# Four gated blocks of attention and feed-forward on one core: the third attention's first instructions, and a gate's transposes, in another order

## Chip, cores and metric

The kernel runs on one core of a Trainium2 chip. The metric is the device time of one execution in microseconds, the median of repeated runs. The core's engines work through queues of their own, in the order in which the program was written, and meet at semaphores: PE (TensorE, matrix products and transposes; PEld is its weight load), DVE (VectorE), ACT (ScalarE), POOL (GpSimd) and SP, which here only issues DMAs.

## The reference, cut to what matters

`x` has 2 batches of 512 rows of 128 numbers; a context has 2 x 154 keys of 96 numbers. Four blocks follow each other, each an attention over the context and a feed-forward part, both added to `x` behind a gate:

```python
for n in range(4):
    x = x + tanh(g_xattn[n]) * attention_n(layernorm(x), ctx_768)
    x = x + tanh(g_ffn[n]) * ffn_n(layernorm(x))
```

The change lies in the third block (n = 2). Its attention has 4 heads of 32, its feed-forward part is a mixture of experts, 2 shared and 16 routed, of which each row takes 4:

```python
# attention 2
qp, kp, vp = q @ Wq.T, kv @ Wk.T, kv @ Wv.T          # 4 heads of 32
attn = softmax(qh @ kh.T * 32 ** -0.5)
out = merge(attn @ vh) @ Wo.T + bo
# ffn 2
probs = softmax(xt @ router_w.T)
topk_p, topk_i = top_k(probs, 4)
gate = zeros_like(probs).at[rows, topk_i].add(topk_p)
shared = einsum('tse,she->th', gelu(up_s), shared_down)
routed = einsum('tre,rhe->th', gelu(up_r) * gate[:, :, None], routed_down)
```

## The kernel before

`x` stays on the chip as 8 tiles of 128 rows (X); tiles 0 to 3 are the first batch, 4 to 7 the second. Everything is float32, so a product goes through PE in two passes and shows as two matmuls. The whole program is one list of calls for each engine, written out by hand: `attention(layers, eng, kind, first, last)` is called once for every engine (`kind` is "pe", "act", "dve" or "pool") with the same steps i, and what it calls in a step, and in which order, is the order in that engine's queue. No scheduler changes it. Waits are on semaphores that count what is done.

**The third attention** is `attention([2], ...)` from step -1 on, one tile for each step. In step i:

- `prepare` brings later tiles: DVE's layer statistics of tile i+5 (`dve_a_stats`, L211 and L213), POOL's root of the variance and the output bias (`pool_a`, L217, L219, L711), DVE's normalized tile i+4 (`dve_a_apply`, L223, xn, which waits for POOL's root), PE's transpose of tile i+3 (`pe_xT`, L768) and ACT's copy of it (`act_xT`, L782, xT). The first four tiles come from the stage before.
- PE computes the scores of tile i (`pe_scores`, L628), the query product of tile i+2 (`pe_q`, L798), the transposes of tile i-2's probabilities (`pe_turn`, L678, L679) and the values of tile i-3 (`pe_pv`, L698, L699). A query product waits until ACT has copied the queries of the tile before it, because both use one place in PSUM.
- DVE takes the negative row maximum of tile i (`dve_max`, L638, nm) when the scores are there, and normalizes tile i-1 (`dve_norm`, L661, L665, L666).
- ACT computes the exponentials of tile i in two halves (`act_exp`, L653), waiting for the maximum, and between them copies the transposed probabilities of tile i-2 (`act_pt`, L685) and the queries of tile i+2 (`act_q`, L815, qT).

X is brought up to date at L717. **The mixture** (`pe_f2`, `act_f2`, `dve_f2`) works in 18 steps n, nine blocks of experts for each batch, two experts in a block; the first block of each nine is the shared pair. PE's up product of step n+2 (L1574), ACT's Gelu (L1616), DVE's weighing by the gate (`weigh`, L1637), PE's down product of step n (L1587). After the down product, `f2_side(eng, kind, n)` puts side work into a step. For the second batch's gate that is: the router's logits in step 3 (L1034), DVE's softmax and top four in step 4 (`dve_gate2b`, to L1486, RW), and then `pe_rt(eng, 3)` with four transposes of RW (L1050) and `act_rt(eng, 3)`, which copies them to RT (L1057).

RT goes a long way from there. SP waits for it, writes it to memory (`sp_rows`, L1068), waits for that write, and then reads it back row by row, each row spread over the 64 partitions of an expert (`sp_spread`, L1079): two spreads for each step of the second batch, 16 in all, in the tiles called VOM in the profile. The weighing of step 10 is the first that needs them.

Of the kernel before, what the change touches and what calls it, by code (L numbers as in the profile page):

```python
# [29 lines left out]
TILES = B * SEQ // P  # L30
# [48 lines left out]
def build(nc, x, w128, w96, rows, mask, cf32, cbf, out):  # L79
# [531 lines left out]
    def sview(u):  # L611
        return [bank[2 * (u % 2) + i] for i in range(2)]

    def pe_scores(pe, l, t, g):
        u = UNIT0[l] + UNITS[l] * t + g
        a = TILES * l + t
        pe.wait_ge(S["exps"], u + 1)
        if g == 0:
            pe.wait_ge(S["q_sb"] if l >= 2 else S["xt_sb"], (a + 1) if l < 2 else (a - 2 * TILES + 1))
            if t == 0:  # L620
                pe.wait_ge(S["g_sb"], KV0[l + 1])
                if l == 1:
                    pe.wait_ge(S["mask_ready"], 1)
        lhs = (qT if l >= 2 else xT)[:, t % 2, :]
        for i in range(2):
            dst = sview(u)[i][:, 0:2 * KEYS]
            h = 4 * g + 2 * i
            mm = pe.matmul(dst, lhs, G[l % 2][:, t // TPB, h:h + 2, :], start=True, stop=(l != 1))  # L628
            if l == 1:
                mm = pe.matmul(dst, identb, maskb[:, t % TPB, :].unsqueeze(1).to_broadcast([P, 2, KEYS]),  # L630
                               start=False, stop=True)
        mm.then_inc(S["scores"], 1)

    def dve_max(dve, l, t, g):
        u = UNIT0[l] + UNITS[l] * t + g
        dve.wait_ge(S["scores"], u + 1)
        dve.wait_ge(S["exps"], u + 1)
        last = dve.tensor_reduce((nmr if l == 1 else nm)[:, u % 2, :].rearrange("p (i h) -> p i h", i=2),  # L638
                                 psum[:, 2 * (u % 2):2 * (u % 2) + 2, 0:2 * KEYS].rearrange("p i (h k) -> p i h k", h=2), AX.X, ALU.max, negate=True)
        if l == 1:  # L640
            last.then_inc(S["rawmax"], 1)
            dve.wait_ge(S["rawmax"], u - UNIT0[1] + 1)
            last = dve.tensor_scalar(nm[:, u % 2, :], nmr[:, u % 2, :], MASKED_ROW, None, ALU.min)  # L643
        last.then_inc(S["negmax"], 1)
# [139 lines left out]
    def qbank(l, t):  # L784

        return bank[5][:, P:2 * P] if l == 2 and t >= 2 else bank[6][:, 0:P]
# [13 lines left out]
    def act_q(act, l, t):  # L800
        if l < 2:
            return
        q = TILES * (l - 2) + t
        act.wait_ge(S["q_psum"], q + 1)
        if l == 3:
            act.wait_ge(S["scores"], UNIT0[3])
            if t >= 2:
                act.wait_ge(S["sr_psum"], t - 1)
        elif q >= 2:
            act.wait_ge(S["scores"], UNIT0[l] + UNITS[l] * (t - 1))  # L810
        src = qbank(l, t)
        if l == 3:
            act.activation(qT[:, t % 2, :], src, ACT.Identity, bias=bq_s[:, :], scale=SCALE[l]).then_inc(S["q_sb"], 1)
        else:
            act.activation(qT[:, t % 2, :], src, ACT.Copy, scale=SCALE[l]).then_inc(S["q_sb"], 1)  # L815
# [4 lines left out]
    def prepare(eng, kind, layers, i):  # L820

        per = UNITS[layers[0]]
        for p in ([i % 4] if per == 4 else (3, 2, 1, 0)):
            at, tile = divmod(i // 4 + 1 if per == 4 else i + 5 - p, TILES)
            if 0 <= at < len(layers):
                l = layers[at]
                if kind == "dve" and (l, p, tile) != (2, 1, 3):
                    (dve_a_stats, dve_a_apply, dve_a_apply2, nothing)[p](eng, l, tile)
                if kind == "pool" and p == 0:
                    pool_a(eng, l, tile)  # L830
                if l == 2 and p == 3 and tile >= 2:
                    continue
                if kind == "pe":
                    ((nothing, nothing, nothing, pe_xT) if l == 1 else (nothing, nothing, pe_xT, pe_q))[p](eng, l, tile)
                if kind == "act":
                    ((nothing, nothing, nothing, act_xT) if l == 1 else (nothing, nothing, act_xT, act_q))[p](eng, l, tile)

    def attention(layers, eng, kind, first, last):


        us = [(l, t, g) for l in layers for t in range(TILES) for g in range(UNITS[l])]
        n = len(us)
        per = UNITS[layers[0]]
        for i in range(first, n + last):
            if kind != "dve":
                prepare(eng, kind, layers, i)
                for at, l in enumerate(layers):
                    ahead(eng, kind, l, i - at * TILES * per)
                    gate(eng, kind, l, 0, i - at * TILES * per)
            if kind == "pe":  # L850
                if 0 <= i < n:
                    pe_scores(eng, *us[i])
                if layers == [2] and 2 <= i + 2 < TILES:
                    pe_q(eng, 2, i + 2)
                if 2 <= i < n + 2:
                    pe_turn(eng, *us[i - 2])
                if 3 <= i < n + 3:
                    pe_pv(eng, *us[i - 3])
            if kind == "act":
                if i == n - 1:  # L860
                    act_pt(eng, *us[i - 2])
                if 0 <= i < n:
                    act_exp(eng, *us[i], half=0)
                if 2 <= i < n + 2 and i != n - 1:
                    act_pt(eng, *us[i - 2])
                if layers == [2] and 2 <= i + 2 < TILES:
                    act_q(eng, 2, i + 2)
                if 0 <= i < n:
                    act_exp(eng, *us[i], half=1)
            if kind == "dve":  # L870
                if 4 <= i < n + 4 and us[i - 4][2] == per - 1:
                    dve_xupd(eng, *us[i - 4][0:2])
                prepare(eng, kind, layers, i)
                for at, l in enumerate(layers):
                    ahead(eng, kind, l, i - at * TILES * per)
                if 0 <= i < n:
                    dve_max(eng, *us[i])
                if 1 <= i < n + 1:
                    dve_norm(eng, *us[i - 1])
                for at, l in enumerate(layers):  # L880
                    gate(eng, kind, l, 0, i - at * TILES * per)
                if layers[0] == 0 and n + 1 <= i <= n + 2:
                    for r in range(2):
                        dve_f1_weigh(eng, 2 * (i - n - 1) + r)
# [34 lines left out]
    def ahead(eng, kind, l, i):  # L919

        per = UNITS[l]

        def tile(at):
            return tile_at(l, i, at)
        if kind == "dve" and tile(0) is not None:
            dve_f_stats(eng, l, tile(0))
        if kind == "pool" and tile(0) is not None:
            pool_f_ln(eng, l, tile(0))  # L930
        if kind == "dve" and tile(1) is not None:
            dve_f_apply(eng, l, tile(1))
            if l == 0:
                dve_f0_fp8(eng, tile(1))
        turn = tile([5, 3, 2, 2][l])
        if kind == "pe" and turn is not None:
            (pe_f0_turn if l == 0 else pe_y)(eng, l, turn)
        if kind == "act" and turn is not None:
            (act_f0 if l == 0 else act_y)(eng, l, turn)
        if l == 0 and tile(6) is not None:  # L940
            if kind == "pe":
                pe_f0(eng, tile(6))
            if kind == "dve":
                dve_f0_out(eng, tile(6))
        if l == 1:
            sim_norm(eng, kind, i)
# [583 lines left out]
    def f2_side(eng, kind, n):  # L1530
        if n < 3:
            if kind == "pe":
                pe_y(eng, 2, 5 + n)
            if kind == "act":
                act_y(eng, 2, 5 + n)
        if n == 0 and kind == "dve":
            dve_f_apply(eng, 2, 7)
        if n == 3:
            if kind == "pe":
                pe_logits(eng, 2, 1)  # L1540
            if kind == "dve":
                dve_gate2a(eng, 1)
            if kind == "act":
                act_gate2(eng, 1)
        if n == 4 and kind == "dve":
            dve_gate2b(eng, 1, 0)
            dve_gate2b(eng, 1, 1)
        if n == 5:
            if kind == "pe":
                pe_rt(eng, 3)  # L1550
            if kind == "act":
                act_rt(eng, 3)
        first3(eng, kind, *divmod(n, NUP))
# [755 lines left out]
```

## Time and profile before

| | us |
|---|---|
| median of 3 runs | 470.68 (470.51 to 471.21) |
| the profiled execution | 470.98 |
| its span, first to last instruction | 469.2 |
| PE busy | 454.3 (97%) |
| DVE busy | 338.0 (72%) |
| ACT busy | 260.5 (56%) |
| POOL busy | 108.4 (23%) |

The profile is of one execution. A busy PE is no PE at its peak, but the gaps in it are real waits. The third attention begins with its first scores at 323.2 us and ends at about 352.5; the mixture follows, and its last down product ends at about 392.8. A row of the timeline gives the start, the duration (of all that it sums, if there is an xN), the engine, the line, and in brackets how long the engine had been idle before and which engine, tile and line released it.

### The profile page before, as it was taken

How to read it: one execution, taken by the hardware profiler on the slowest of the kernel's cores; microseconds unless marked ns; L12 is line 12 of the kernel's file. 1: busy time of each engine (PE TensorE's matmuls, PEld its weight loads, DVE VectorE, ACT ScalarE, POOL GpSimd, SP SyncE). 2: the span in 40 equal slices, each digit the busy share in tenths (PEclk: the TensorE clock that was granted, in tenths of full speed). 3: DMA queues.
4: the chain of work that ended last, by engine and by line, in shares of the span. 5: the costliest groups of instructions: out<-in, count | busy, mean ns of one | idle time of the engine just before them, and what ended most of it. 6: DMA issues, size and time to landing. Idle time of an engine off the chain costs nothing.

```text
span 469.2 us, 11179 instructions
## 1 busy us (share of the span) xinstructions
PE 454.3 (97%) x3997; PEld 360.9 (77%) x4000; DVE 338.0 (72%) x927; ACT 260.5 (56%) x915; POOL 108.4 (23%) x232
## 2 busy tenths in 40 slices
PE   8999999999999999999999999998999899999996
PEld 4666688888887888887799989696887665666675
DVE  1465788888889888879777553667887657677764
ACT  3545788877777777776840121413875434343452
POOL 1000112111221422231020000207235521153542
PEclk9999999999999999999999999999999999999999
DMA  8930400000000000000243742150003240000000
GB/s 210 281 138 4 179 1 2 1 1 3 2 1 1 1 2 1 1 2 1 78 168 124 257 143 92 37 174 14 3 1 86 71 143 0 3 3 3 2 25 24
DMA packets 15030, 26.82 MB, mean 57 GB/s; under 512 B 2464, under 2 KB 5504, under 8 KB 14592
## 3 DMA queue, kind: packets, MB, share of 16 engines
q1 hardware_dynamic: 14576, 25.81, 17.7%
q8 instruction: 32, 0.52, 0.5%
q10 hardware_dynamic: 400, 0.31, 0.2%
q14 instruction: 22, 0.18, 0.1%
HBM read 25.45 MB, written 0.66 MB: 56 GB/s over the span
## 4 chain that ended last, share of the span: by engine, by line
PE 87%; DVE 8%; ACT 3%; issue 2%; POOL 0%; DVEq 0%; ACTq 0%
PE psum L628 14%; PE psum L698 12%; PE psum L1242 9%; PE psum L678 6%; PE psum L1684 5%; PE psum L1830 3%; PE psum L1574 3%; PE psum L699 3%; PE psum L1587 3%; PE psum L322 3%; PE psum L1434 2%; PE psum L297 2%; PE psum L1781 2%; PE psum L302 2%; PE psum L336 2%
## 5 line engine op out<-in xcount | busy, mean ns | idle before, releaser
L653 ACT ACTIVATE E<-psum,nm 128x154 f32<-128x154 f32 x288 | 110.1, 394 | 47.8 <-DVE nm L643 24.3
L628 PE MATMUL psum<-G,xT 128*128 128x308 f32 x256 | 82.5, 428 | 0.0
L698 PE MATMUL psum<-VOM,PT 128*128 128x128 f32 x576 | 76.4, 275 | 0.5 <-DVE X L717 0.4
L698 PEld LDWEIGHTS psum<-VOM,PT 128*128 128x128 f32 x576 | 70.0, 192 | 1.0 <-DVE X L717 1.0
L653 ACT ACTIVATION_READ_ACCUMULATOR E<-psum,nm 128x1 f32 x288 | 60.2, 209 | 0.0
L685 ACT ACTIVATE PT<-psum 128x640 f32<-128x640 f32 x72 | 50.6, 703 | 2.3 <-PE psum L679 2.2
L665 DVE TENSOR_TENSOR NM<-E,rr 128x512 f32<-128x512 f32 x72 | 50.0, 694 | 2.5
L628 PEld LDWEIGHTS psum<-G,xT 128*128 128x128 f32 x256 | 41.8, 191 | 10.3 <-issue 5.6
L678 PEld LDWEIGHTS psum<-cf_sb,NM 128*128 128x128 f32 x288 | 33.9, 141 | 18.8 <-issue 8.9
L678 PE MATMUL psum<-cf_sb,NM 128*128 128x128 f32 x288 | 43.8, 275 | 3.1 <-ACT PT L685 1.7
L1242 PE MATMUL psum<-w_sb 128*128 128x192 f32 x256 | 43.9, 326 | 0.0
L1242 PEld LDWEIGHTS psum<-w_sb 128*128 128x128 f32 x256 | 41.4, 189 | 0.1
L217 POOL TENSOR_SCALAR ve<-mv 128x1 f32<-128x1 f32 x40 | 9.1, 229 | 137.2 <-DVE mv L213 136.5
L638 DVE TENSOR_REDUCE nm<-psum 128x4 f32<-128x616 f32 x40 | 31.9, 796 | 9.8 <-PE psum L628 9.0
L1692 DVE TENSOR_REDUCE nm<-psum 128x6 f32<-128x924 f32 (+1 forms) x24 | 24.3, 1014 | 14.2 <-PE psum L1684 14.1
L638 DVE TENSOR_REDUCE nmr<-psum 128x4 f32<-128x616 f32 x32 | 25.5, 797 | 10.5 <-PE psum L630 9.9
L239 POOL TENSOR_SCALAR vef<-mvf 128x1 f32<-128x1 f32 x32 | 6.5, 202 | 112.3 <-DVE mvf L234 111.9
L1264 DVE TENSOR_TENSOR w_sb<-YT,VOM 128x512 f32<-128x512 f32 x32 | 21.7, 695 | 14.0 <-PE psum L1242 13.0
L699 PE MATMUL psum<-VOR,PT 128*128 128x128 f32 x144 | 27.8, 275 | 0.0
L1587 PEld LDWEIGHTS psum<-w_sb 128*128 128x128 f32 x144 | 18.7, 191 | 8.1 <-issue 7.0
L1801 ACT ACTIVATE VOM<-psum 128x1024 f32<-128x1024 f32 x16 | 15.5, 1022 | 14.8 <-PE psum L1783 14.8
L1684 PE MATMUL psum<-G,qT 64*128 64x462 f32 (+1 forms) x96 | 23.0, 557 | 0.2 <-DVE nm L1692 0.2
(281 smaller groups left out, 879.7 us busy)
## 6 DMA issues: line engine op xcount, KB each, us to landing
VOM<-r_rows SPq DMA_DIRECT2D x32, 256.0 KB, 3.7
VOM<-r_rows SPq DMA_DIRECT2D x58, 128.0 KB, 3.0
w_sb<-in_w SPq DMA_DIRECT2D x1, 2056.0 KB, 7.3
w_sb<-in_w SPq DMA_DIRECT2D x1, 1610.0 KB, 12.3
w_sb<-in_w SPq DMA_DIRECT2D x1, 1024.0 KB, 11.3
w_sb<-in_w SPq DMA_DIRECT2D x5, 192.0 KB, 7.7
w_sb<-in_w SPq DMA_DIRECT2D x3, 256.0 KB, 7.5
X<-in_x SPq DMA_DIRECT2D x1, 512.0 KB, 13.4
```

What stands on the lines that cost most here:

```text
L628: mm = pe.matmul(dst, lhs, G[l % 2][:, t // TPB, h:h + 2, :], start=True, stop=(l != 1))
L638: last = dve.tensor_reduce((nmr if l == 1 else nm)[:, u % 2, :].rearrange("p (i h) -> p i h", i=2), psum[:, 2 * (u % 2):2 * (u % 2) + 2, 0 ...
L653: a = act.activation(E[:, u % 2, j, 0:KEYS], sview(u)[j // 2][:, (j % 2) * KEYS:(j % 2 + 1) * KEYS], ACT.Exp, bias=nm[:, u % 2, j:j + 1], ...
L665: dve.tensor_tensor(NM[:, u % 2, :, :], E[:, u % 2, :, 0:P], r.to_broadcast([P, 4, P]), ALU.mult)
L678: pe.transpose(bank[4][:, j * P:(j + 1) * P], NM[:, u % 2, j, :], ident)
L685: act.activation(PT[:, u % 2, :, :], psum[:, 4:6, :].rearrange("p b q -> p (b q)")[:, 0:5 * P].rearrange("p (j q) -> p j q", j=5), ACT.Cop ...
L698: pe.matmul(o, PT[:, u % 2, j, :], VOM[l % 2][:, t // TPB, 4 * g + j, :], start=(g == 0 and j == 0), stop=False)
L699: pe.matmul(o, PT[:, u % 2, 4, :], VOR[l % 2][:, t // TPB, g, :], start=False, stop=(g == UNITS[l] - 1)).then_inc(S["pv"], 1)
L1242: mm = pe.matmul(qkv_at(b)[:, i // 2, i % 2, :], weighted[r % 4][:, i * P:(i + 1) * P], w("qkv", 192, 192 * e), start=(e == 0 and i % 2 == ...
L1587: mm = pe.matmul(down_bank[b][:, i * C:(i + 1) * C], src[:, i * P:(i + 1) * P], w("down", 128, 128 * k), start=(k == 0 and i == 0), stop=( ...
L1684: mm = pe.matmul(bank[s3_bank(t, g) + i][:, 0:n * KEYS], qT[r, t % 3, :], K3[t // TPB][r, HEADS3[g], :], start=True, stop=True)
L1692: dve.tensor_reduce(dst, psum[:, at:at + 2, 0:n * KEYS].rearrange("p i (h k) -> p i h k", h=n), AX.X, ALU.max, negate=True).then_inc(S["ma ...
```

## The change

Three edits in `attention` hold for the third attention alone (`third`), one in `f2_side`:

- DVE takes the maximum of tile 0 ahead of the step's `prepare`, so ahead of the normalized tile 4 and the statistics of tile 5.
- PE computes the scores of tile 1 ahead of the step's `prepare`, so ahead of the transpose of tile 4.
- ACT copies the queries of tiles 2 and 3 ahead of the exponentials of tiles 0 and 1, not between their halves.
- In the mixture, the transposes of RW and the copy to RT stand behind step 6 instead of step 5.

```diff
+            third = layers == [2]
+            if kind == "pe" and third and i == 1:
+                pe_scores(eng, *us[i])
+            if kind == "dve" and third and i == 0:
+                dve_max(eng, *us[i])
             if kind != "dve":
                 prepare(eng, kind, layers, i)
...
             if kind == "pe":
-                if 0 <= i < n:
+                if 0 <= i < n and not (third and i == 1):
                     pe_scores(eng, *us[i])
...
             if kind == "act":
+                if third and 0 <= i < 2:
+                    act_q(eng, 2, i + 2)
                 if i == n - 1:
                     act_pt(eng, *us[i - 2])
                 if 0 <= i < n:
                     act_exp(eng, *us[i], half=0)
...
-                if layers == [2] and 2 <= i + 2 < TILES:
+                if third and 2 <= i < TILES - 2:
                     act_q(eng, 2, i + 2)
...
-                if 0 <= i < n:
+                if 0 <= i < n and not (third and i == 0):
                     dve_max(eng, *us[i])
...
-        if n == 5:
+        if n == 6:
             if kind == "pe":
                 pe_rt(eng, 3)
             if kind == "act":
```

The lines below the edits move down by up to eight in the changed kernel. DVE's queue at the start of the third attention, before; BN_STATS and BN_AGGR are the statistics (of tiles 4 and 5 in the first two pairs), TENSOR_SCALAR is the normalized tile, TENSOR_REDUCE the maximum:

```order
L211 BN_STATS st<-X 128x6 [waits xupd]
L213 BN_AGGR mv<-st 128x2 [waits stats]
L223 TENSOR_SCALAR xn<-X,mv,rstd 128x128 [waits rstds,xt_psum]
L211 BN_STATS st<-X 128x6 [waits xupd]
L213 BN_AGGR mv<-st 128x2 [waits stats]
L638 TENSOR_REDUCE nm<-psum 128x4 [waits exps,scores]
L223 TENSOR_SCALAR xn<-X,mv,rstd 128x128 [waits rstds,xt_psum]
```

and in the changed kernel:

```order
L211 BN_STATS st<-X 128x6 [waits xupd]
L213 BN_AGGR mv<-st 128x2 [waits stats]
L638 TENSOR_REDUCE nm<-psum 128x4 [waits exps,scores]
L223 TENSOR_SCALAR xn<-X,mv,rstd 128x128 [waits rstds,xt_psum]
L211 BN_STATS st<-X 128x6 [waits xupd]
L213 BN_AGGR mv<-st 128x2 [waits stats]
L223 TENSOR_SCALAR xn<-X,mv,rstd 128x128 [waits rstds,xt_psum]
```

The first maximum has moved from behind the statistics of tile 5 to ahead of the normalized tile 4.

PE's queue in the mixture, steps 5 to 7, before; the products 128x512 are up products (steps 7, 8 and 9), those with w_sb alone are down products (steps 5, 6 and 7), those with RW the gate's transposes:

```order
L1574 MATMUL psum<-YT,w_sb 128x512 [waits gelu_ready]
L1587 MATMUL psum<-w_sb 128x128 [waits ys_ready]
L1587 MATMUL psum<-w_sb 128x128 x3
L1050 MATMUL psum<-cf_sb,RW 16x128 [waits gate,rw]
L1050 MATMUL psum<-cf_sb,RW 16x128 x3
L1574 MATMUL psum<-YT,w_sb 128x512 [waits gelu_ready]
L1587 MATMUL psum<-w_sb 128x128 [waits ys_ready]
L1587 MATMUL psum<-w_sb 128x128 x3
L1574 MATMUL psum<-YT,w_sb 128x512 [waits y_sb,gelu_ready]
```

and in the changed kernel:

```order
L1582 MATMUL psum<-YT,w_sb 128x512 [waits gelu_ready]
L1595 MATMUL psum<-w_sb 128x128 [waits ys_ready]
L1595 MATMUL psum<-w_sb 128x128 x3
L1582 MATMUL psum<-YT,w_sb 128x512 [waits gelu_ready]
L1595 MATMUL psum<-w_sb 128x128 [waits ys_ready]
L1595 MATMUL psum<-w_sb 128x128 x3
L1058 MATMUL psum<-cf_sb,RW 16x128 [waits gate,rw]
L1058 MATMUL psum<-cf_sb,RW 16x128 x3
L1582 MATMUL psum<-YT,w_sb 128x512 [waits y_sb,gelu_ready]
```

The transposes have moved behind one more up product and one more down product.

## Rows read from the trace of the kernel before

**Rows 1.** The page, chain that ended last: shares of the span by engine.

```profile
PE 87%; DVE 8%; ACT 3%; issue 2%; POOL 0%; DVEq 0%; ACTq 0%
```

**Rows 2.** Busy time by window: stretch, length, engines' busy us (instructions), clock, DMA.

```profile
330.00:340.00 10.00, 9.33 (x69) 8.18 (x67) 8.51 (x24) 8.03 (x36) 2.58 (x7) 1.00 0.00 2
370.00:380.00 10.00, 10.00 (x60) 7.37 (x59) 4.59 (x9) 3.74 (x7) 2.00 (x4) 1.00 0.46 141
```

**Rows 3.** Timeline of the third attention's ramp, from the second maximum to q(5).

```profile
327.22 0.46 PE L798 MATMUL psum<-xT,w_sb 128*128 128x128 f32 x2 [0.83 <-issue]
...
327.89 0.18 DVE L661 RECIPROCAL rr<-rs 128x4 f32<-128x4 f32 x1
...
328.31 1.26 PE L628 MATMUL psum<-G,qT 128*128 128x308 f32 x4
...
329.47 0.18 DVE L213 BATCH_NORM_AGGREGATE mv<-st 128x2 f32<-128x6 f32 x1
...
329.61 0.80 DVE L638 TENSOR_REDUCE nm<-psum 128x4 f32<-128x616 f32 x1
...
330.45 0.39 ACT L653 ACTIVATE E<-psum,nm 128x154 f32<-128x154 f32 x1 [0.52 <-DVE nm L638]
...
331.78 0.28 ACT L815 ACTIVATE qT<-psum 128x128 f32<-128x128 f32 x1
...
332.16 0.46 PE L798 MATMUL psum<-xT,w_sb 128*128 128x128 f32 x2 [0.67 <-ACT qT L815]
```

**Rows 4.** Timeline of the mixture, the second gate's transposes and the work around them.

```profile
368.89 1.63 DVE L1637 TENSOR_TENSOR w_sb<-w_sb,VOM 128x512 f32<-128x512 f32 x2
...
368.93 0.60 PE L1050 MATMUL psum<-cf_sb,RW 128*16 128x128 f32 x4 [1.29 <-DVE RW L1486]
...
369.57 0.59 ACT L1057 ACTIVATE RT<-psum 16x512 f32<-16x512 f32 x1 [2.19 <-PE psum L1050]
...
369.80 0.19 PEld L1587 LDWEIGHTS psum<-w_sb 128*128 128x128 f32 x1 [0.24 <-DVE w_sb L1637]
...
370.23 1.05 PE L1587 MATMUL psum<-w_sb 128*128 128x128 f32 x8
...
371.12 1.02 PE L1574 MATMUL psum<-YT,w_sb 128*128 128x512 f32 x2
```

**Rows 5.** Timeline of the ramp's start: first scores, DVE's and POOL's rounds.

```profile
323.23 1.26 PE L628 MATMUL psum<-G,qT 128*128 128x308 f32 x4
...
324.61 0.35 DVE L223 TENSOR_SCALAR xn<-X,mv,rstd 128x128 f32<-128x128 f32 x1 [1.02 <-POOL rstd L219]
...
325.19 0.18 DVE L213 BATCH_NORM_AGGREGATE mv<-st 128x2 f32<-128x6 f32 x1
325.29 0.78 DVE L638 TENSOR_REDUCE nm<-psum 128x4 f32<-128x616 f32 x1
325.57 0.19 POOL L217 TENSOR_SCALAR ve<-mv 128x1 f32<-128x1 f32 x1
...
326.50 0.35 DVE L223 TENSOR_SCALAR xn<-X,mv,rstd 128x128 f32<-128x128 f32 x1 [0.44 <-POOL rstd L219]
...
327.18 0.78 DVE L638 TENSOR_REDUCE nm<-psum 128x4 f32<-128x616 f32 x1
```

**Rows 6.** SP's spreads, their landing, and the weighings and PE of steps 10 and 11.

```profile
371.76 1.08 SPq L1079 DMA_DIRECT2D VOM<-r_rows  x2
...
373.52 1.24 SPq L1079 DMA_DIRECT2D VOM<-r_rows  x2
...
375.49 0.68 DVE L1637 TENSOR_TENSOR w_sb<-w_sb,VOM 128x512 f32<-128x512 f32 x1
...
376.67 0.69 DVE L1637 TENSOR_TENSOR w_sb<-w_sb,VOM 128x512 f32<-128x512 f32 x1 [0.49 <-DMA VOM<-r_rows]
...
377.24 1.05 PE L1587 MATMUL psum<-w_sb 128*128 128x128 f32 x8
...
DMA to landing us min/median/max: 2.7/3.1/3.3
```

## The prediction

> **What bounds the kernel now.** I read the chain that ended last first: 87% of the span is PE [rows 1], so the reader looks for the stretches in which PE waits, and asks what comes late there. The change touches two. In the third attention's ramp the windows by ten microseconds [rows 2] show PE at 9.33 of 10 us between 330 and 340; the missing 0.67 us is one single wait, PE's query product of tile 5 at 332.16, which waits for ACT's copy of the queries of tile 4 [rows 3]. From there PE runs without a gap, so what moves that instruction moves all that follows. In the expert stage PE waits 1.29 us at 368.93 for the second gate's weights RW, and from 370 to 380 it is busy 10.00 of 10 us [rows 2, 4]: there too a delay goes to the end undiminished, since no later wait is set by anything but work that itself follows PE.
>
> In what follows max(k), exp(k), norm(k) are the maximum, the exponentials and the normalization of tile k of the third attention; xn(k) is DVE's normalized tile, q(k) PE's query product, qT(k) ACT's copy of it.
>
> **The ramp, first maximum ahead (DVE).** I follow the ramp back from q(5). q(5) at 332.16 waits for qT(4) at 331.78, which stands 1.33 us behind the start of exp(2) at 330.45, and that waited 0.52 us for max(2), which started at 329.61 [rows 3]. max(2) was ready from two sides at once: PE's scores ended at 328.31 + 1.26 = 329.57, and DVE's own statistics (329.47, followed 0.10 us later by the next instruction, as 325.19 is by 325.29) let it go at 329.57 too [rows 3, 5]. So DVE has no slack at max(2); whatever delays DVE before it delays q(5).
>
> Now DVE's queue. Before, DVE takes xn(4) at 324.61, the moment that POOL's reciprocal root arrives (it waited 1.02 us for it), then the statistics of tile 5, which end at 325.19 + 0.18 = 325.37; POOL's round for tile 5 begins at 325.57, and its result is used by xn(5) at 326.50, 1.13 us after the statistics. max(0), 325.29 to 326.07, lies inside this round and costs DVE nearly nothing [rows 5]. After the change max(0) stands ahead of xn(4). Its scores end at 323.23 + 1.26 = 324.49, so with the 0.04 us seen at max(2) it starts at 324.53: just before xn(4) could start. xn(4) then waits for it. From the start of a maximum to the next instruction DVE needs 0.71 us (327.18 to 327.89), so xn(4) starts at 325.24, 0.63 later. From here the spacings of before hold: statistics end at 326.00, POOL's round again 1.13, xn(5) at 327.13, and during the round DVE has nothing to do, since max(0) is gone from it. max(1), 0.68 behind xn(5), starts at 327.81 instead of 327.18, and the first normalization at 328.52 instead of 327.89. DVE works without a gap from there: 329.47 - 327.89 = 1.58 us to the last statistics, 330.10, and max(2) at 330.20 instead of 329.61. **That is +0.59.** exp(2), qT(4) and q(5) follow at the spacings of before: q(5) at 332.75 instead of 332.16. Term: +0.6 us. Its bounds: +0.3, if POOL's round is 0.3 shorter when DVE leaves it alone, and +0.7, if POOL's bias of tile 4 (which waits for xn(4)) gets in front of the round.
>
> **The ramp's other two edits.** The copy of the queries of tile 2 moves ahead of exp(0), into time in which ACT waits; so does the second scores' place, ahead of the transpose of tile 4, since that transpose would wait for xn(4) (now later) and the scores need nothing of it. Both help PE: q(3), which idled 0.83 us before 327.22 [rows 3], goes about 1.3 us earlier, and exp(0) starts 0.76 earlier with max(0) (325.29 to 324.53). But max(1) and max(2) do not become earlier by that, their scores being in time already, and PE only comes sooner to the next thing that waits for DVE. I cost both at nothing; the cover is DVE's queue. If DVE were not the bound, they would be worth something (second rival).
>
> **The second gate a step later.** The transposes of RW move from behind the down product of step 5 to behind that of step 6 (PE), and the copy of RT moves behind one more Gelu (ACT), whose input is there. What PE gains: instead of waiting until 368.93 it does the up product of step 8 in the gap. But next is the down product of step 6, which needs DVE's weighing, and DVE begins the first of the two at 368.89, behind the same RW; the row of weight loads puts its end at about 369.78 (released 369.80) [rows 4]. So down(6) starts at about 369.82, takes 371.12 - 370.23 = 0.89 us, and the transposes start at 370.71 and take 0.44 (four passes at the 0.11 us of its eight). The next up product starts at 371.15; before, 371.12 [rows 4]. Gain: none.
>
> What it costs: RT is copied 369.57 - 368.93 = 0.64 us behind the start of the transposes, so at 371.35 instead of 369.57, 1.78 us later, and with it SP's write of the rows to memory, and the sixteen spreads queued behind that write on SP. The first two spreads (one pair for each weighing) are issued from 371.76 to 372.84, the second of them at about 372.24 (an issue of the steady pair takes about 0.60: 1.24 for two). A spread lands 3.1 us after its issue; that the row of 376.67, which waits 0.49 us for one issued at 373.52, bears out (376.62) [rows 6]. So the first pair landed at about 375.34, and the weighing of step 10 ran at 375.49 without a wait, 1.07 us ahead of PE's down product at 377.24. With 1.78 added the pair lands at 377.12, the weighing takes 377.16 to 377.85, and PE goes on at about 377.89 instead of 377.24: **+0.65.** The later pairs are issued about 1.24 us apart, and PE takes 1.75 for a step (0.89 for a down product, and 370.23 - 368.93 - 0.44 = 0.86 for an up product), so they catch up, and it stays one stall. Bounds from the landing times: 2.7 us gives +0.25, 3.3 gives +0.85 [rows 6]; PE's small gain or loss at 371.12 is within 0.1. Behind the late weighing in DVE's queue stand the fourth attention's first statistics, needed microseconds later.
>
> Here a rule of the Trainium skill speaks against this step. DMA: Bandwidth & Descriptors, section Rules for kernel authors, says to issue a transfer early and wait for it late, so that its fixed cost overlaps; the step does the opposite. The same page (section Anatomy of one DMA, for transfers issued by another engine) fits about 2.0 us plus the bytes over 436 GB/s, from which I estimate 2.3 us for 128 KB: by that figure the pair lands at 376.3, before it is wanted, and this term is 0. The trace has 3.1 us for these transfers, and I take that.
>
> **Sum.** The profiled execution took 470.98 us (span 469.20 and 1.78 around it), 0.30 above the median of the runs, 470.68. 470.98 + 0.59 + 0.65 = 472.22, so against the median 471.92: **471.9**, with the bounds of both terms (+0.55 to +1.55) 471.2 to 472.2.
>
> **Rivals.**
> 1. *The spreads are hidden after all.* Landing at 2.7 us or a bit of slack on PE leaves the gate near 0 (at most +0.25), and only the ramp's +0.6 stays: 471.3. For it: the slack of 1.07 is a large part of the 1.78, and DMA landing varies. Against: the weighing of step 11 was already waiting for its transfer before. 20%.
> 2. *ACT, not DVE, paces the ramp, and the change wins.* Place: POOL's round between the statistics of tile 5 and xn(5). It decides when this round, 1.13 us now, comes down to 0.50 or less, for then xn(5) keeps its 326.50 and DVE is no later than before. exp(0) is 0.76 earlier, the 0.52 that ACT waited for max(2) falls away, and q(5) comes up to 1.28 earlier: 470.68 - 1.28 + 0.65 = 470.05, or 469.4 if the spreads are hidden too. Against: both of POOL's rounds that the rows show end in a waiting DVE. 10%, half at each time.
> 3. *The ramp's delay is swallowed*, by PE's idle time before q(5) or by a shorter round, and the gate alone counts: 471.3. Against: q(5) waits by one chain without slack. 8%.
> 4. *Both a good deal worse*: weighing beside POOL's work takes longer (the two at 368.89 took 1.63 us, not twice 0.69) and the stall recurs at step 11: another 0.7 us, 472.6. 6%.
>
> That the change does not do what it says is excluded by the order of the instructions; nothing else moves.
>
> **How the numbers follow.** The forecast has 56%. The measurement can tell a change of about 0.2%, 0.94 us. Slower by more: the forecast less the 3% of it that falls under that, and rival 4: 0.59. Within: rivals 1 and 3, half of 2, and those 3%: 0.20 + 0.08 + 0.05 + 0.03 = 0.36. Faster: the other half of 2, 0.05. The range leaves out rival 2 and rival 4 and some of the edges: 470.9 to 472.4.
>
> **What would show it.** DVE's first maximum at about 324.5 and xn(4) 0.6 later; a wait of DVE for POOL's rstd of about 1 us before xn(5); max(2) about 0.6 later, and PE's q(5) still waiting for qT(4). In the expert stage no PE wait for RW, but one for the weighing of step 6, RT copied 1.8 us later, a new wait of DVE for the spreads before step 10, and PE's new stall there of about 0.65. It is wrong if xn(5) is not later than before, or if the weighing of step 10 finds its transfer landed.

## The result, and the profile of the changed kernel

Measured in turns with the kernel before, the changed kernel took 472.66 us (median of 8 runs, 471.68 to 473.64) against 470.71 (8 runs, 470.50 to 471.27): a ratio of 1.0036, interval 1.0027 to 1.0045. It is slower, by more than the 0.2% that can be told from no change, and the median lies 0.26 us above the predicted range. Two later sessions gave 472.50 against 470.89 (1.0029, 1.0018 to 1.0041) and 472.33 against 470.96 (1.0025, 1.0014 to 1.0036). Over all sessions it is 472.50 (20 runs) against 470.95 (95 runs): +1.55.

The execution that was profiled took 471.68 us, the lowest of its eight, with a span of 469.9. Set beside the 470.98 of the profile before, that is only +0.70, and the first thing to see is why. The first scores of the third attention start at 322.76; before, at 323.23 [rows 5]. The third attention began 0.47 us earlier, though nothing in the change touches what comes ahead of it. The busy times of the first hundred microseconds show that the offset is already there (stretch, length, then busy us and instructions of PE, PEld, DVE, ACT, POOL, the clock, DMA): the changed kernel, which had got through 743 matmuls by then,

```profile
0.00:100.00 100.00, 97.73 (x743) 72.69 (x744) 66.61 (x174) 63.89 (x223) 11.53 (x36) 1.00 0.31 96
```

and the kernel before, with 739:

```profile
0.00:100.00 100.00, 97.74 (x739) 72.44 (x740) 66.10 (x174) 63.36 (x221) 11.53 (x36) 1.00 0.33 96
```

So I read every trace from its first scores on, and compare **the rest of the execution**: its time less the start of the first scores. Before it is 470.98 - 323.23 = 147.75 us. The changed kernel was profiled three times, once in each session: 148.92, 148.86 and 149.02. From the first scores on the change costs 1.17, 1.11 and 1.27 us. There is only one trace of the kernel before, so how far its 147.75 would vary is not known.

The ramp, in the timeline of the changed kernel (start, duration, engine, line, operation, and in brackets the idle time before and what ended it):

```profile
322.76 1.27 PE L628 MATMUL psum<-G,qT 128*128 128x308 f32 x4
...
324.07 0.80 DVE L638 TENSOR_REDUCE nm<-psum 128x4 f32<-128x616 f32 x1 [0.97 <-PE psum L628]
...
324.79 0.34 DVE L223 TENSOR_SCALAR xn<-X,mv,rstd 128x128 f32<-128x128 f32 x1
...
325.75 0.19 POOL L217 TENSOR_SCALAR ve<-mv 128x1 f32<-128x1 f32 x1
...
326.68 0.35 DVE L223 TENSOR_SCALAR xn<-X,mv,rstd 128x128 f32<-128x128 f32 x1 [1.14 <-POOL rstd L219]
...
327.36 0.78 DVE L638 TENSOR_REDUCE nm<-psum 128x4 f32<-128x616 f32 x1
...
329.72 0.78 DVE L638 TENSOR_REDUCE nm<-psum 128x4 f32<-128x616 f32 x1
...
332.25 0.46 PE L798 MATMUL psum<-xT,w_sb 128*128 128x128 f32 x2 [0.77 <-ACT qT L815]
```

max(0) waits for its scores and starts 0.72 us ahead of xn(4). xn(5) now waits 1.14 us for POOL, where it waited 0.44 [rows 5]: the round that max(0) used to lie in has become a wait. Counted from the first scores, max(2) comes at 6.96 instead of 6.38 and q(5) at 9.49 instead of 8.93 [rows 3, 5]. That is +0.56, and q(5) waits for qT(4) as before.

The gate, in the timeline of the changed kernel:

```profile
368.96 1.63 DVE L1645 TENSOR_TENSOR w_sb<-w_sb,VOM 128x512 f32<-128x512 f32 x2
...
369.83 1.16 PE L1595 MATMUL psum<-w_sb 128*128 128x128 f32 x8 [1.25 <-DVE w_sb L1645]
...
370.83 0.60 PE L1058 MATMUL psum<-cf_sb,RW 128*16 128x128 f32 x4
...
371.26 1.02 PE L1582 MATMUL psum<-YT,w_sb 128*128 128x512 f32 x2
371.46 0.59 ACT L1065 ACTIVATE RT<-psum 16x512 f32<-16x512 f32 x1 [2.25 <-PE psum L1058]
...
373.65 5.56 SPq L1087 DMA_DIRECT2D VOM<-r_rows  x9
...
377.05 0.69 DVE L1645 TENSOR_TENSOR w_sb<-w_sb,VOM 128x512 f32<-128x512 f32 x1 [1.34 <-DMA VOM<-r_rows]
...
377.80 1.16 PE L1595 MATMUL psum<-w_sb 128*128 128x128 f32 x8 [0.26 <-DVE w_sb L1645]
378.48 0.69 DVE L1645 TENSOR_TENSOR w_sb<-w_sb,VOM 128x512 f32<-128x512 f32 x1 [0.73 <-DMA VOM<-r_rows]
```

PE's wait for RW (1.29 us, [rows 4]) has become a wait of 1.25 for the weighing behind the same RW, and the up product stands 2.30 us behind the start of the two weighings, before 2.23: PE gains nothing. RT is copied 2.50 us behind it instead of 0.68 [rows 4]. The weighing of step 10, which waited for nothing [rows 6], waits 1.34 us for its spread, and the down product of step 10 comes 8.84 us behind the two weighings instead of 8.35 [rows 4, 6]: +0.49. This first product after the stall takes 1.16 us, not 1.05 [rows 6], which adds some 0.1.

In the windows by ten microseconds of the changed kernel the new stall shows as 9.74, where before it was 10.00 [rows 2]; the 9.15 between 330 and 340 lacks the wait of 0.77 before q(5) and the end of a shorter one before it:

```profile
330.00:340.00 10.00, 9.15 (x64) 8.03 (x65) 8.50 (x23) 7.94 (x35) 2.73 (x7) 1.00 0.01 2
370.00:380.00 10.00, 9.74 (x58) 6.91 (x59) 4.09 (x8) 3.12 (x6) 1.10 (x4) 1.00 0.33 105
```

The chain that ended last has a DMA in it now, 1% of the span, which it had not [rows 1]:

```profile
PE 85%; DVE 8%; issue 3%; ACT 3%; DMA 1%; POOL 0%; SPq 0%; DVEq 0%; ACTq 0%
```

### The profile page after: what moved, and what is told of

Its sections match the earlier page's. It is cut to its first block, busy times and chain, and to the rows that moved or that the text cites. A ratio compares the mean times of both kernels' runs of the same rounds, so it can differ in the third digit from the quotient of the medians.

```text
span 469.9 us, 11179 instructions
## 1 busy us (share of the span) xinstructions
PE 454.3 (97%) x3997; PEld 360.5 (77%) x4000; DVE 338.1 (72%) x927; ACT 260.8 (56%) x915; POOL 109.1 (23%) x232
## 4 chain that ended last, share of the span: by engine, by line
PE 85%; DVE 8%; issue 3%; ACT 3%; DMA 1%; POOL 0%; SPq 0%; DVEq 0%; ACTq 0%
PE psum L628 14%; PE psum L698 12%; PE psum L1250 9%; PE psum L678 6%; PE psum L1692 5%; PE psum L1838 3%; PE psum L699 3%; PE psum L322 3%; PE psum L1595 2%; PE psum L1442 2%; PE psum L1789 2%; PE psum L297 2%; PE psum L1582 2%; PE psum L302 2%; PE psum L336 2%
```

## The experiments

The theory: the first maximum ahead exposes POOL's round (the ramp's +0.6), and the gate's late copy exposes the spreads (the gate's +0.65); the two add up, and the other edits are worth nothing by themselves. Rivals: only one of the two is real; or it is not the exposed round but the other edits of the ramp. Diffs are against the kernel before, unless said otherwise. All the runs in one table; the last three columns are of the profiled execution: when its first scores start, its rest less 147.75, and q(5) behind the first scores (before 8.93):

| kernel | median us (runs) | before (runs) | ratio, interval | first scores | rest | q(5) |
|---|---|---|---|---|---|---|
| ramp alone | 471.54 (11) | 470.97 (33) | 1.0014, 1.0005 to 1.0023 | 323.01 | +0.54 | 9.49 |
| gate alone | 471.79 (11) | 470.97 | 1.0015, 1.0006 to 1.0023 | 323.68 | +0.76 | 8.93 |
| ramp without the maximum | 471.18 (11) | 470.97 | 1.0003, 0.9994 to 1.0012 | 322.99 | +0.60 | 9.59 |
| transposes between products | 470.57 (11) | 470.97 | 0.9990, 0.9981 to 0.9999 | 323.02 | -0.34 | 8.92 |
| change, second session | 472.50 (6) | 470.89 (24) | 1.0029, 1.0018 to 1.0041 | 323.05 | +1.11 | 9.48 |
| gate two steps later | 474.35 (6) | 470.89 | 1.0076, 1.0062 to 1.0091 | 323.91 | +2.46 | |
| ramp, early statistics | 470.27 (11) | 470.89 | 0.9981, 0.9972 to 0.9990 | 323.54 | -0.92 | 8.03 |
| both repairs | 469.98 (11) | 470.89 | 0.9980, 0.9971 to 0.9988 | 323.93 | -1.29 | 8.01 |
| change, third session | 472.33 (6) | 470.96 (30) | 1.0025, 1.0014 to 1.0036 | 323.46 | +1.27 | 9.46 |
| maximum alone | 471.69 (11) | 470.96 | 1.0012, 1.0004 to 1.0021 | 323.99 | +0.54 | 9.47 |
| early statistics alone | 470.65 (11) | 470.96 | 0.9993, 0.9984 to 1.0002 | 323.69 | -0.04 | 8.90 |
| early statistics, gate late | 471.09 (12) | 470.96 | 1.0001, 0.9992 to 1.0010 | 322.99 | -0.19 | 8.03 |

### The two parts apart

The ramp's three edits, with the gate where it was (against the changed kernel, cut):

```diff
-        if n == 6:
+        if n == 5:
```

> The change without its last edit: the three edits of the third attention's ramp, the second gate's transposes behind step 5 as before. Theory (spreads): both parts cost what the two profiles show, the ramp 0.56 us, and the rest of the change's 1.95 us comes from the gate, whose spreads now end PE's wait and land at times that differ from run to run. Then this kernel takes 0.5 to 0.7 us more than the kernel before, and its runs lie as close together as those of before (some 0.8 us). Rival (ramp): the gate costs its 0.47 us in every run and the excess is the ramp's; then this kernel takes about 1.5 us more and its runs spread over some 2 us. Rival (swallowed): the ramp's delay is made up elsewhere, under 0.2 us.

The gate's edit alone:

```diff
-        if n == 5:
+        if n == 6:
```

> The kernel before with the last edit alone: the second gate's transposes and the copy to RT behind step 6. Theory (spreads): 1.0 to 1.6 us more than before, runs spread over 1.5 to 2 us; in the profiled run PE's wait before the down product of step 10 ends with a weighing that waited for its spread, and the profiled run's own time follows that wait. Rival (ramp): 0.5 us more, runs as close together as before. Rival (first trace holds): the wait is hidden in most runs, under 0.3 us.

In the timeline of the kernel with the gate's edit alone, the weighing of step 10 waits for its spread, and PE's down product for the weighing:

```profile
377.57 0.69 DVE L1637 TENSOR_TENSOR w_sb<-w_sb,VOM 128x512 f32<-128x512 f32 x1 [1.50 <-DMA VOM<-r_rows]
...
378.31 1.16 PE L1587 MATMUL psum<-w_sb 128*128 128x128 f32 x8 [0.42 <-DVE w_sb L1637]
```

Both are slower by themselves, the ramp by 0.57 us and the gate by 0.82 in their medians, 0.54 and 0.76 in the rest of the execution. The two parts are real and neither hides the other; the intervals (up to 0.0009 on either side) do not tell 0.57 from 0.82. Their sum, 1.39 by the medians and 1.30 by the rest, lies between what the change costs in its three traces (1.11 to 1.27) and in its medians over all sessions (1.55). The 1.0 to 1.6 us expected of the gate alone were too much: they were meant to explain the whole +1.95 of the first session, and they don't. The runs of the gate alone spread no wider than those of the kernel before (1.28 against 1.37 us), so the landing of the spreads does not show in the spread of the times.

### Which edit of the ramp

The maximum in its old place, the other two edits of the ramp kept (PE's second scores and ACT's queries ahead):

```diff
+            third = layers == [2]
+            if kind == "pe" and third and i == 1:
+                pe_scores(eng, *us[i])
...
+                if third and 0 <= i < 2:
+                    act_q(eng, 2, i + 2)
```

> The ramp's edits without the first maximum: queries of tiles 2 and 3 copied ahead of the exponentials, scores of tile 1 ahead of the transpose of tile 4, gate as before. Theory: the ramp's cost is the first maximum's alone, so max(2) starts as early after the first scores as before (6.4 us) or a little earlier, and the time is that of before, 0 to 0.3 us less. Rival: the reordered queries or scores cost something themselves; then 0.3 us or more above before.

The maximum ahead, and nothing else:

```diff
+            third = layers == [2]
+            if kind == "dve" and third and i == 0:
+                dve_max(eng, *us[i])
...
-                if 0 <= i < n:
+                if 0 <= i < n and not (third and i == 0):
                     dve_max(eng, *us[i])
```

> The kernel before with the first maximum alone moved ahead of tile 4; queries, second scores and gate as before. Theory: the whole of the ramp's cost is in it, q(5) stands 0.5 to 0.8 us later behind the first scores than before (9.4 to 9.7 instead of 8.93), and the time is 0.5 to 0.8 above before. Rival (the cost needs the other edits with it): under 0.3 above before.

Without the maximum the ratio is 1.0003 and max(2) comes 6.35 us behind the first scores, as before; with it alone the ratio is 1.0012, the rest +0.54 and q(5) 9.47. The whole cost of the ramp is the maximum's. The kernel without it was expected 0 to 0.3 us below the kernel before and stands 0.21 above, which its interval does not tell from no change. The DVE rows of the kernel with the maximum alone read like those of the changed kernel, with the same wait for POOL (timeline):

```profile
325.30 0.80 DVE L638 TENSOR_REDUCE nm<-psum 128x4 f32<-128x616 f32 x1 [0.97 <-PE psum L628]
326.02 0.34 DVE L223 TENSOR_SCALAR xn<-X,mv,rstd 128x128 f32<-128x128 f32 x1
...
327.90 0.35 DVE L223 TENSOR_SCALAR xn<-X,mv,rstd 128x128 f32<-128x128 f32 x1 [1.13 <-POOL rstd L219]
```

The +0.60 in the rest of the kernel without the maximum is another matter, told in the last section.

### A repair of the ramp

If the exposed round is the cause, it must pay to give POOL its statistics sooner, so that the round lies beside max(0) again. DVE's statistics and POOL's root are taken one tile earlier in the third attention, on top of the ramp's edits, with the gate as before:

```diff
+                if l == 2 and p == 0 and kind in ("dve", "pool"):
+                    for s in ((4, 5) if tile == 4 else (tile + 1,)):
+                        if s < TILES and kind == "dve":
+                            dve_a_stats(eng, 2, s)
+                        elif s < TILES:
+                            pool_ln(eng, ln_index(2, s))
+                    if kind == "pool":
+                        pool_xbias(eng, 2, tile)
+                    continue
```

> The change's ramp (gate as before), and in it DVE's statistics and POOL's root one tile earlier: tile 5's statistics directly behind tile 4's, ahead of the first maximum, and so on. POOL's round for tile 5 then lies beside the first maximum again. Theory (the first maximum cost because it left DVE waiting for that round): xn(5) waits for nothing, the maximum of tile 2 starts about 5.4 us after the first scores instead of 6.4 (before) and 7.0 (change), and the time is 0.5 to 1.1 us below before. Rival (DVE is not what holds the ramp, ACT or PE is): as slow as the ramp alone, 0.5 us above before, or like before. A drop of PE's granted clock in the gap that PE has until the second exponentials may take some of the gain back.

The same edit without any of the ramp's:

> The kernel before, its ramp's order kept but for DVE's statistics and POOL's root, which come one tile earlier as in the early-statistics kernel. Theory: without POOL's wait max(1) starts about 0.5 us earlier, but the queries that PE waits for still stand among the exponentials, so max(2) gains only 0.3 to 0.5: 0.2 to 0.5 us below before. Rival (the early statistics do all of the gain, the change's three edits none): 0.6 to 0.9 below before.

With the ramp's edits, 470.27: faster than the kernel before by 0.62 us, ratio 0.9981. Its timeline:

```profile
323.54 1.27 PE L628 MATMUL psum<-G,qT 128*128 128x308 f32 x4
...
324.85 0.80 DVE L638 TENSOR_REDUCE nm<-psum 128x4 f32<-128x616 f32 x1 [0.57 <-PE psum L628]
...
325.15 0.55 POOL L219 TENSOR_TENSOR rstd<-ve,half 128x1 f32<-128x1 f32 x1
...
326.24 0.33 DVE L223 TENSOR_SCALAR xn<-X,mv,rstd 128x128 f32<-128x128 f32 x1
...
329.02 0.80 DVE L638 TENSOR_REDUCE nm<-psum 128x4 f32<-128x616 f32 x1
...
331.57 0.46 PE L798 MATMUL psum<-xT,w_sb 128*128 128x128 f32 x2 [0.55 <-ACT qT L815]
```

POOL's root for tile 5 runs at 325.15, beside max(0), and xn(5) waits for nothing. It stands 2.70 us behind the first scores (before 3.27 [rows 5], changed 3.92), max(2) 5.48 (6.38, 6.96) and q(5) 8.03 (8.93, 9.49). This is the point that the second rival named: with the round out of the way the ramp's edits win, 0.90 us here.

The early statistics alone give almost nothing of it: 0.9993, which is not told from no change, the rest -0.04 and q(5) at 8.90. The median, 0.31 below before, lies in the 0.2 to 0.5 expected, but max(2), which was to gain 0.3 to 0.5, comes 6.36 us behind the first scores, as before (6.38). There DVE is early, but PE is not. In the timeline of that kernel PE's transpose waits for ACT's copy of xT, and max(2) for the scores behind it, which come 5.06 us after the first ones, as before (5.08 [rows 3, 5]):

```profile
328.61 0.30 PE L768 MATMUL psum<-cf_sb,xn 128*128 128x128 f32 x1 [0.49 <-ACT xT L782]
328.75 1.26 PE L628 MATMUL psum<-G,qT 128*128 128x308 f32 x4
...
330.05 0.80 DVE L638 TENSOR_REDUCE nm<-psum 128x4 f32<-128x616 f32 x1 [0.38 <-PE psum L628]
```

So the ramp has two chains of nearly the same length into max(2), DVE's by POOL's round and PE's by ACT's copies, as the prediction's reading of 329.57 said from both sides. Shortening either alone gives nothing; both together give 0.9.

### Where the gate may stand

The gate's work two steps later than before:

```diff
-        if n == 5:
+        if n == 7:
```

> The kernel before with the gate's transposes and RT's copy behind step 7, one step later again than in the change. Theory (the spreads' landing sets PE's wait before the down product of step 10): no slack is left, so each further step of 1.75 us shows whole; 0.8 + 1.75, 2.3 to 2.7 us more than before. Rival (the cost of the last edit lies in PE's or ACT's order around step 6, not in the spreads): about the same as with step 6, 0.5 to 1.0 us more.

In the rest of the execution +2.46, 1.70 more than the gate alone's 0.76, and a step of PE takes 1.75: this second step comes at nearly its full price. In the timeline of this kernel the weighing of step 10 and PE behind it wait:

```profile
379.55 0.69 DVE L1637 TENSOR_TENSOR w_sb<-w_sb,VOM 128x512 f32<-128x512 f32 x1 [3.26 <-DMA VOM<-r_rows]
...
380.29 1.16 PE L1587 MATMUL psum<-w_sb 128*128 128x128 f32 x8 [2.19 <-DVE w_sb L1637]
```

The medians say more, +3.46, where 2.3 to 2.7 were expected. Part of it is that three of the six runs had a mean clock of 0.996 (474.58 to 475.77, the others 473.83 to 474.12), and that the first scores of the profile are late (323.91). The median of the three others is still +3.21; that 0.75 stays open.

PE idled for RW before, and the next thing in its queue that needs no RW is the up product of step 8. So the transposes go behind that product and ahead of the down product of step 6, and the copy of RT behind the Gelu of step 8:

```diff
-        if n == 5:
-            if kind == "pe":
-                pe_rt(eng, 3)
+        if n == 6:
             if kind == "act":
...
+            if n == 6:
+                pe_rt(pe, 3)
```

> The kernel before with the second gate's transposes put between the up product of step 8 and the down product of step 6 (PE), the copy to RT behind the Gelu of step 8. The up product then fills PE's wait for RW, and the transposes start when RW is there, at the same time as before, so the spreads are issued no later. Theory: the down product of step 6 starts at the end of its weighing, 369.82 instead of 370.23, so about 0.4 us less than before, runs as close together as before. Rival: PE's order in this stretch does not matter to the end, 0 us; or RT's copy comes later behind the Gelu and the spreads stall PE, 0.2 us or more above before.

Timeline of this kernel:

```profile
368.68 1.63 DVE L1637 TENSOR_TENSOR w_sb<-w_sb,VOM 128x512 f32<-128x512 f32 x2
...
368.72 0.60 PE L1050 MATMUL psum<-cf_sb,RW 128*16 128x128 f32 x4 [0.45 <-DVE RW L1486]
...
369.37 0.59 ACT L1057 ACTIVATE RT<-psum 16x512 f32<-16x512 f32 x1 [0.46 <-PE psum L1050]
369.55 1.16 PE L1585 MATMUL psum<-w_sb 128*128 128x128 f32 x8 [0.22 <-DVE w_sb L1637]
```

The up product fills the wait for RW, the transposes fill the wait for the weighing, and RT is copied 0.69 us behind the weighings' start, as before (0.68). The rest of the execution is 0.34 us shorter, the median 0.40, ratio 0.9990. It shows what the gate's edit could have had: PE's gap was there to be filled, but with the transposes in it, not behind it.

### Both repairs together, and a crossing

Early statistics with the ramp's edits, and the transposes between the products:

> Both together: the ramp with early statistics, and the gate's transposes between the up product of step 8 and the down product of step 6 (0.40 us below before alone). Theory: 0.9 to 1.5 us below before. Rival as for the early statistics: 0.4 us below before or less.

469.98 against 470.89, ratio 0.9980 (0.9971 to 0.9988): it beats both kernels, the changed one by 2.5 us. In the rest of the execution the two repairs add up to -1.29 (-0.92 and -0.34).

The early statistics with the ramp's edits, and the gate as in the change:

```diff
-        if n == 5:
+        if n == 6:
```

> The early-statistics ramp with the gate behind step 6 as in the change. Theory (the two parts add up): the ramp's gain of 0.6 to 0.9 and the gate's cost of 0.6 to 0.8 cancel, within 0.3 us of before. Rival (the parts make each other worse): 0.5 us or more above before.

Gain and loss meet: 1.0001; the rest is -0.19, which is -0.92 and +0.73. The gate's cost in the trace is thus the same whether the ramp is as before (0.76) or early (0.73).

### The change again

The changed kernel itself, in the sessions of the other kernels, for its size:

> The changed kernel itself, on the same chip as the three below. The parts alone measured 0.57 us (ramp) and 0.82 us (gate) above the median of before, 1.4 together; the changed kernel measured 1.95. Theory (parts add up): about 1.4 us more than before, 1.2 to 1.6. Rival (the parts make each other worse): 1.8 to 2.1 again.

> The changed kernel a third time, with the three below on one chip. The traces so far give 0.56 us for the ramp and 0.57 to 0.75 for the gate, 1.1 to 1.3 together; its two medians stood 1.95 and 1.61 above those of before. Theory (sampling of the start, which lies 322.8 to 323.9 us before the first scores from run to run, and nothing else): 1.2 to 1.5 us more than before. Rival (a third cost that the traces do not show): 1.6 to 2.0 again.

Both traces show the same waits, and the rest is +1.11 and +1.27. The medians stand 1.61 and 1.37 above the kernel before, less than the 1.95 of the first session; 1.2 to 1.6 and 1.2 to 1.5 were expected.

## Why the prediction was right and wrong

The predicted times, counted from the first scores (ramp) and from the start of the two weighings (gate), beside the changed kernel's:

| step | predicted | measured |
|---|---|---|
| max(0) | 1.30 | 1.31 |
| xn(4) | 2.01 | 2.03 |
| xn(5) | 3.90 | 3.92 |
| max(2) | 6.97 | 6.96 |
| q(5) | 9.52 | 9.49 |
| copy of RT | 2.46 | 2.50 |
| weighing of step 10 | 8.27 | 8.09 |
| down product of step 10 | 9.00 | 8.84 |

**The ramp, right.** Each wait is where it was put. POOL's round takes 1.14 us, as before, although DVE now idles beside it, so the shorter round of the lower bound did not come. The term, +0.59, measured 0.56, 0.55 and 0.53 in three traces of the change. The other two edits are worth nothing here, as said, and the cover named for them, DVE's queue, is the right one.

**The gate, right, with one piece missing.** +0.65 was predicted. The down product of step 10 came 0.49 late in the first trace, and the product after the stall took 0.11 more, a piece that the sum did not have: 0.60. In the four other traces with this edit it is 0.56 and 0.74 (the change again, its rest less the ramp's 0.55 and 0.53), 0.76 (alone) and 0.73 (with early statistics). They follow the time from RT's copy to the weighing of step 10: 5.59 us in the first trace, and 5.56, 5.74, 5.75 and 5.72 in these; the prediction's was 5.81. From the issue of the pair's second spread to the weighing the prediction had 3.14 us; it was 2.91 in the first trace, and 2.87 to 3.06 in the four others. In the first trace the landing that was taken too long and the piece that was left out nearly cancel, so that 0.65 comes so close to 0.60 is in part luck. The median landing of the second gate's sixteen spreads is 3.0 in the changed kernel (before 3.1 [rows 6]), that of all 58 is 2.9, from this view of the line that issues them:

```profile
who waited for it (us, times):
  DVE w_sb L1645: 2.1, 2
...
DMA to landing us min/median/max: 2.8/2.9/4.0
```

The two waits are those of steps 10 and 11. The Trainium skill's fit (DMA: Bandwidth & Descriptors, section Anatomy of one DMA), which the prediction set against its own 3.1, gave 2.3 us, an estimate, and a term of 0. The 2.9 us from issue to weighing in the first trace, and PE's new wait of 0.26 us behind it, decide against that. The Trainium skill's advice to issue early (DMA: Bandwidth & Descriptors, section Rules for kernel authors), which the step went against, agrees with the stall.

**The rivals.** The first (spreads hidden) and the third (ramp swallowed) fall by the two parts apart. The second's condition does not hold in the change, and where it was made to hold, it gave 0.90 of the 1.28 that were priced: q(5) still waits 0.55 for qT(4) there, since ACT copies it behind half of exp(2) and the probabilities. The fourth named 472.6 us, which is nearly the first session's median, but not by its mechanism as far as the traces show: the stall did recur at DVE in step 11 (0.73), but without a further wait of PE in any of the three traces of the change.

**What failed is the last step, from the sum to the time and its range.** By the rest of the execution the sum, +1.24, is within 0.13 of all three traces. But then 0.30 was taken off, because the profiled execution stood that much above the median of three runs. Over 95 runs the median of the kernel before is 470.95, as good as the profiled execution's 470.98: that term measured 0.03, the three runs were low, and the 471.9 should have been 472.2. And the range's upper end, 472.4, is the upper bound of the two terms, 472.2, with 0.2 more for which nothing is given, as if a median had hardly a spread. On the base of 470.95 the same bounds reach to 472.5, which takes in the medians of the two later sessions (472.50 and 472.33), and the first, 472.66, still lies 0.16 above. Single runs of the changed kernel spread by a standard deviation of 0.54 us (20 runs), the first eight by 0.65, from which I estimate some 0.25 for a median of eight; the start of the first scores, ahead of which no instruction was moved, lies anywhere from 322.76 to 323.99 in the fourteen traces.

What stays open: the medians of all sessions (+1.55) are some 0.4 above the mean of the three traces (+1.18), the first session's (+1.95) 0.8. The low base does not explain that 0.8, for in the first session the kernel before was itself at 470.71. A difference of 0.4 between median and trace is no more than the other kernels of the table show (-0.39 to +0.38, but for the gate two steps later, where it is 1.0). Of the runs that were not profiled there is no trace. Whether that time lies ahead of the first scores by chance, or some of it belongs to the change, these runs don't tell.

## What to carry to other kernels

Here an instruction that lay in another engine's round trip cost nearly nothing, and 0.55 us once it was moved out: before moving such an instruction ahead, ask what fills the hole that it leaves, and move the producer of the round (here the statistics) ahead with it. When an engine idles at a wait, put the waiting work behind the next piece that needs nothing, but no further, since what hangs on it (here a copy, a write and sixteen reads) moves along. And sum against the traces, but set the time and its range on the spread of many runs, not on the median of three.

## What the runs showed of the hardware

**TensorE's clock fell behind a gap that moving PE's work had made.** In the kernel without the maximum, PE's second scores and query products run earlier, and PE then waits 1.90 us in one piece, where PE's longest wait in the ramp of the kernel before is 0.83 us [rows 3]. Its windows of two microseconds show PE busy 0.24 of 2.00, and behind it a mean granted clock of 0.72 and then 0.50, which is the level of 1.2 GHz, though PE had work throughout:

```profile
324.00:326.00 2.00, 1.86 (x11) 1.27 (x9) 1.43 (x4) 0.43 (x2) 1.30 (x4) 1.00 0.00 0
326.00:328.00 2.00, 0.24 (x2) 0.28 (x3) 1.68 (x6) 2.00 (x11) 1.30 (x4) 1.00 0.00 0
328.00:330.00 2.00, 2.00 (x10) 1.62 (x10) 1.97 (x6) 1.51 (x9) 0.83 (x4) 0.72 0.03 8
330.00:332.00 2.00, 2.00 (x8) 1.65 (x7) 1.35 (x5) 1.82 (x8) 0.86 (x2) 0.50 0.00 0
332.00:334.00 2.00, 2.00 (x16) 1.78 (x15) 1.18 (x3) 1.08 (x8) 0.00 (x0) 0.93 0.00 0
```

The gap itself, and four score products that take 1.94 us there instead of 1.26 [rows 3]:

```profile
327.76 0.30 PE L768 MATMUL psum<-cf_sb,xn 128*128 128x128 f32 x1 [1.90 <-ACT xT L782]
...
330.81 1.94 PE L628 MATMUL psum<-G,qT 128*128 128x308 f32 x4
```

max(2) was as early as before, but q(5) came at 9.59 instead of 8.93, without waiting for anything but PE itself: that is the +0.60 in this kernel's rest. Three of its eleven runs had such a mean clock (0.996), the other eight 1.000. The times of the three, 471.00 to 471.34, lie among those of the eight, 470.70 to 471.58, so the price shows in the trace and not in the medians. A longer wait need not do it. In the profile of the gate two steps later PE waited 2.19 us, and its windows show a clock of 1.00 during the wait and behind it, while three other runs of that kernel have 0.996:

```profile
378.00:380.00 2.00, 0.11 (x1) 0.00 (x0) 0.45 (x1) 0.60 (x1) 0.00 (x0) 1.00 0.81 207
380.00:382.00 2.00, 1.71 (x10) 1.38 (x11) 1.32 (x4) 0.00 (x0) 0.01 (x1) 1.00 0.78 198
```

**The start of a stage, 320 us into the program, differs by 1.2 us over the fourteen traces,** by 0.70 over the three of the changed kernel alone, and the offset is there in the first hundred microseconds. In all fourteen, the fewer matmuls are done by then, the later the first scores are: from 743 (shown above, first scores at 322.76) to 732 in the kernel with the maximum alone (323.99), and 733 in the kernel with both repairs (323.93):

```profile
0.00:100.00 100.00, 97.73 (x733) 71.86 (x734) 65.41 (x172) 63.14 (x220) 10.96 (x36) 1.00 0.31 96
```

What sets it, these runs don't show.
